# Layer 0's sums read back from the DRAM table instead of completed in SBUF

**Profile.** How to read it: one execution, slowest core, us unless ns; L and a number is a source line. 1 busy time by engine, 2 the same in 40 slices (tenths; PEclk the granted TensorE clock), 3 DMA queues, 4 the chain that set the end, 5 groups by cost and what they waited for, 6 DMA issues and landing times. The chain is left out here.

```text
span 4703.1 us, 43660 instructions
## 1 busy us (share of the span) xinstructions
PE 1643.0 (35%) x11155; PEld 1264.4 (27%) x11155; DVE 2719.7 (58%) x7417; ACT 837.3 (18%) x1563; POOL 3244.6 (69%) x3175
## 2 busy tenths in 40 slices
PE   6825532455555651330115544245554000000000
PEld 1211212455554551330114444234343000000000
DVE  8957764888888886851325242167775666661000
ACT  1001102233332330100001111034443111100000
POOL 0057777777777774677764777777775777767777
PEclk9967766788887885555555555566666555555555
DMA  7031141111111113001000000111121222210000
GB/s 254 15 126 26 28 146 40 39 40 42 40 42 38 42 43 122 24 14 14 14 12 17 24 25 25 26 45 53 53 56 44 59 59 59 59 33 13 13 13 12
DMA packets 152129, 217.11 MB, mean 46 GB/s; under 512 B 57498, under 2 KB 130034, under 8 KB 149874
## 3 DMA queue, kind: packets, MB, share of 16 engines
q1 hardware_dynamic: 46914, 147.30, 8.9%
q0 software_dynamic: 101008, 54.93, 6.8%
q10 hardware_dynamic: 4032, 12.85, 0.7%
HBM read 119.82 MB, written 111.09 MB: 49 GB/s over the span
## 5 line engine op out<-in xcount | busy, mean ns | idle before, releaser
L398 POOL DMA_INDIRECT XS<-x_table,idx_i x784 | 846.6, 1080 | 246.6 <-issue 243.3
L398 POOL DMA_INDIRECT got<-x_table,dst_i x392 | 384.0, 980 | 381.2 <-DMA x_table<-XS 250.1
L401 POOL DMA_INDIRECT x_table<-put,row_i x392 | 397.0, 1013 | 193.1 <-issue 123.4
L398 POOL DMA_INDIRECT XS<-x2s_table,kept x392 | 418.3, 1067 | 124.2 <-issue 124.2
L398 POOL DMA_INDIRECT got<-aug_table,src_i x392 | 402.1, 1026 | 129.9 <-issue 119.2
L401 POOL DMA_INDIRECT pay_table<-put,XS x392 | 402.1, 1026 | 119.5 <-issue 119.5
L401 POOL DMA_INDIRECT out_dram<-XS,kept x392 | 376.5, 961 | 150.0 <-issue 127.2
L909 PE MATMUL J_ps<-hot_lo,hot_hi 128*128 128x392 f16 x1584 | 362.7, 367 | 246.6 <-DVE hot_lo L1357 246.6
L941 PE MATMUL J_ps<-XS 128*128 128x196 f16 x1584 | 185.0, 281 | 439.4 <-PEq L351 439.3
L1095 DVE TENSOR_REDUCE sums<-XS 128x28 f32<-128x896 f32 (+1 forms) x113 | 108.7, 962 | 351.9 <-DMA XS<-x_table,idx_i 338.3
L941 PEld LDWEIGHTS J_ps<-XS 128*128 128x128 f16 x1584 | 156.1, 110 | 456.2 <-issue 450.7
(11 more groups left out here) (395 smaller groups left out, 4942.6 us busy)
## 6 DMA issues: line engine op xcount, KB each, us to landing
XS<-key_rows SPq DMA_DIRECT2D x99, 256.0 KB
x_table<-XS SPq DMA_DIRECT2D x1, 14112.0 KB, 36.8
aug_table<-XS SPq DMA_DIRECT2D x1, 14112.0 KB, 38.1
HD<-in_x_dram SPq DMA_DIRECT2D x2, 6272.0 KB, 21.3
x_table<-in_x_dram SPq DMA_DIRECT2D x1, 12544.0 KB, 54.3
XS<-x_table,idx_i POOLq DMA_INDIRECT x784, 2.4
XS<-x_table SPq DMA_DIRECT2D x28, 448.0 KB, 3.2
out_dram<-XS ACTq DMA_DIRECT2D x28, 448.0 KB, 2.6
```

Source lines behind the costliest of these rows:

```text
L398: return pool.indirect_dma_start(dest, None, table, bass.IndirectOffsetOnAxis(ap=rows, axis=0))
L401: return pool.indirect_dma_start(table, bass.IndirectOffsetOnAxis(ap=rows, axis=0), data, None)
```

**Timings so far.**

| quantity | value |
|---|---|
| time, median of 3 runs | 4704.6 us (4700.86 to 4710.61) |
| profiled execution, own time | 4704.87 us |
| its span | 4703.1 us |
| GpSimd (POOL) busy | 3244.6 us (69%) |
| VectorE (DVE) busy | 2719.7 us (58%) |
| TensorE matmuls (PE) busy | 1643.0 us (35%) |
| ScalarE (ACT) busy | 837.3 us (18%) |
| DMA | 217.11 MB, mean 46 GB/s |

**Task.**

```python
# one graph: N = 100000 nodes, E = 50000 edges (src, dst), 32 features
h = relu(layernorm(x))
x = x + segment_sum(edge_weight[:, None] * (h[dst] - h[src]), src)     # layer 0
h = relu(layernorm(x))
x = x + attention(h, src, dst)       # layer 1: 4 heads, softmax and sum per src
h = relu(layernorm(x))
x = x + edge_mlp_max(h, src, dst, edge_attr)      # layer 2: max per dst
h = relu(layernorm(x))
x = x + normalised_sum(h, src, dst)               # layer 3: sum per dst
```

**Modification.** After its four stores of the quarters, SyncE waits until GpSimd's addition of the carries to `x1_table` has landed and until VectorE has finished reading the old PS (`x1_ready` 5), and reads the table's edge part back into PS in four quarters. VectorE no longer adds the carries in PS; each of its 14 turns waits for the quarter that holds its last column. In PS a row that does not end its segment now stays without its carry; only the rows that end one are selected later. The computation of `row6_i`, `moreS` and `tailS` moves from behind the 14 turns to ahead of them.

```diff
--- before.py
+++ after.py
@@ -316,7 +316,7 @@
         hot_turned, hotT_ready = base_ready, high_hot_ready
         keyrow_free, keyrow_in = sems("keyrow_free"), sems("keyrow_in")
         edges_moved, pay_in = sem("edges_moved"), sems("pay_in", 4)
-        x1_ready, x1_stored = sem("x1_ready"), sem("x1_stored")
+        x1_ready, x1_stored, x1_back = sem("x1_ready"), sem("x1_stored"), sems("x1_back", 4)
         idx4_ready = sem("idx4_ready")
         g4_in = sems("g4_in", 10)
         e_ready, p_ready = sem("e_ready"), sem("p_ready")
@@ -601,6 +601,12 @@
             for q in range(4):
                 sp.wait_ge(x1_ready, q + 1)
                 sp.dma_start(x1v[:, q * 98:(q + 1) * 98, :], PS[:, q * 98:(q + 1) * 98, :]).then_inc(x1_stored, 16)
+
+
+            sp.wait_ge(fix_done, 16)
+            sp.wait_ge(x1_ready, 5)
+            for q in range(4):
+                sp.dma_start(PS[:, q * 98:(q + 1) * 98, :], x1v[:, q * 98:(q + 1) * 98, :]).then_inc(x1_back[q], 16)
 
 
             sv = x2s_table[0:EP, :].rearrange("(p t) f -> p t f", t=T)
@@ -1626,11 +1632,10 @@
             link(v.tensor_copy(fix_x1_row[:, :], fix_f[:, 0:1]))
             dve.sem_inc(fix_ready, 1)
             dve.sem_inc(idx4_ready, 1)
-            dve.wait_ge(x1_stored, 64)
-            for f in range(F):
-                ins = v.scalar_tensor_tensor(out=PS[:, :, f], in0=wholeS[:, :], scalar=carry[:, f:f + 1],
-                                             in1=PS[:, :, f], op0=ALU.mult, op1=ALU.add)
-            link(ins)
+            dest_rows(row6_i[:, :], lastS[:, :], PS[:, :, F + 1], DUMP)
+            link(v.tensor_scalar(moreS[:, :], lastS[:, :], -1.0, 1.0, ALU.mult, ALU.add))
+            link(v.tensor_tensor_scan(tailS[:, ::-1], moreS[:, ::-1], onesT[:, :], 1.0, ALU.mult, ALU.mult))
+            dve.sem_inc(x1_ready, 1)
             chain_end()
 
             def per_head(a):
@@ -1667,15 +1672,10 @@
             dve.sem_inc(score_used, 2)
             for u in range(TURNS):
                 cols = slice(u * 2 * C, (u + 1) * 2 * C)
+                dve.wait_ge(x1_back[min(T - 1, (u + 1) * 2 * C - 1) // 98], 16)
                 layernorm_relu(PS[:, cols, 0:F], own_h[u % 2], 2 * C)
                 give_heads(a_src[:, :, cols], 2 * C)
                 chain_end()
-
-            link(v.tensor_scalar(moreS[:, :], lastS[:, :], -1.0, 1.0, ALU.mult, ALU.add))
-            link(v.tensor_tensor_scan(tailS[:, ::-1], moreS[:, ::-1], onesT[:, :], 1.0, ALU.mult, ALU.mult))
-
-            dest_rows(row6_i[:, :], lastS[:, :], PS[:, :, F + 1], DUMP)
-            chain_end()
 
             read_scores()
             link(v.tensor_tensor(back, a_src, per_head(lastS[:, :]), ALU.mult))
```

**Estimate beforehand.** The prediction took GpSimd's row of 392 layer 1 gathers, not VectorE, as the bound. From 4704.6 us it took off 21.3 for the first gather and added 1 for the reads: 4684 us, range 4677 to 4696.

**Effect.** Run time stayed within half a per cent, down by 0.48%.

The changed kernel takes 4684.65 us (median of 6 runs, 4679.12 to 4691.79), the kernel before 4707.26 us beside it (6 runs, 4700.86 to 4714.31). The ratio is 0.9952, 95% interval 0.9939 to 0.9965: 22.6 us less. The profiled execution took 4679.12 us.

The account below looks back on a forecast made before the run.

Parts of the forecast that it names:

- small term: Gathers of layer 1 beside the four reads: landings come late, a loss of 0 to 2 us, entered as 1.
- GpSimd's gathers bound this stretch, not VectorE: Layer 1's row of 392 gathers on GpSimd is the bound; VectorE's own gain of 26.4 us is worth nothing.
- the 22.21 us were a wait that the additions caused: First gather of layer 1: the 32 additions hold it back; without them gathers run on about 21.3 us earlier.
- the strongest rival: First gather or its new table costs the 22.21 us, reads fill DMA for 18 us: 4722 us; slower had chance 0.03.
- the four reads do not hold the gathers back: Readback beside the gathers: 7.2 MB take about 18 us, GpSimd keeps issuing, only landings come late, 0 to 2 us.
- 21.3 us from the first gather: First gather of layer 1: 22.21 us less the 0.96 of the next one, so gathers run on about 21.3 us earlier.
- all that follows moves with it: Behind layer 1's last gather: everything moves forward with it, from 4704.6 to 4684 us.

**Why the prediction was right, and which small term was not.**

**The main cause.** The kernel became 22.6 us faster (4707.26 to 4684.65 us, ratio 0.9952, interval 0.9939 to 0.9965) because layer 1's first gather on GpSimd is no longer held by the 32 additions on VectorE. Before, it lasted 22.21 us and ended 0.9 us behind the last addition; after, it takes 1.01 us. It is the second input in SBUF that holds it: with the same 32 additions in the same unbroken train, but with one of the two tensors read from PSUM, the first gather took 1.01 us and the kernel 21.4 us less than before (medians, 4682.53 and 4703.97 us), though VectorE's train still lasted 25.86 us.

The Trainium skill (SBUF — State Buffer, section Who interferes with whom) states the rule in these terms: a VectorE instruction with two SBUF inputs contends with a GpSimd instruction that reads SBUF, and one with at most one, outside the two-port modes, does not. The two traces and the run with PSUM agree, 22.21 us against 1.01 us.

**Right: GpSimd's gathers bound this stretch, not VectorE.** The prediction put VectorE's 26.4 us of additions at nothing. In the changed kernel VectorE still idles 274.7 us for gathered rows (before 283.4). When its turns were made to start 14 us later, by waiting for the whole readback, the kernel took 4680.55 us, no longer than with the early start, and the stretch from the scatter of the carries to the last gather grew by 1.8 us. When each addition was awaited before the next, VectorE's additions grew to 30.42 us, and the kernel was still 11.0 us faster than before.

**Right: the 22.21 us were a wait that the additions caused.** This was read from two ends that fell together, and the strongest rival was that a first gather is slow by itself, or because its table has just been written. The rival falls: with the additions in place but awaited one by one the first gather took 1.37 us, with them left out 1.01 us, and the table was written just before in each.

**Right: the four reads do not hold the gathers back.** The prediction expected about 18 us at 407 GB/s, and VectorE to begin near 1910 us. DMA ran at up to 406 GB/s, the first turn began at 1909.81 us, and GpSimd started 14 gathers in the first 17.7 us of the reads, at 0.94 to 1.01 us each but for one of 1.52, which began beside a VectorE instruction with two inputs in SBUF. The reads as a whole took longer than the 18 us: where VectorE waited for all four, the last was there 20.7 us after the first was issued. Without reads and additions the stretch from the scatter of the carries to the last gather took 526.8 us, with the reads 526.5. The whole time is less clear: without reads and additions it was 4676.7 us, 27.3 us less than its own before, where the changed kernel had 22.6 us less. The intervals overlap (0.9926 to 0.9959 and 0.9939 to 0.9965), and the traces put the difference behind the last gather, but a cost of the reads of a few microseconds outside the gathers is not excluded.

One reading behind this step was off. The prediction took 0.84 us of work for each gather beside a store at 417 GB/s, from 7.56 us for nine gathers in a window of 10 us; two of the nine are cut by the window's edges, and every whole one in it takes 0.94 to 0.95 us, the same as elsewhere. That the gathers were not held back there holds all the same.

**The sum, and the term it missed.** The prediction had 21.3 us from the first gather, less 1 us of contention. Measured to the start of the last gather it is 23.85 us: 21.2 from the first gather, 0.5 from the scatter ahead of it, which also ran beside the additions (2.12 us, then 1.62), and 2.1 us over the gathers behind it. So the small term had the wrong sign: in place of a loss of 0 to 2 us there was a gain of about 2.6. The 2.1 us are the same interference on a small scale, as here in the changed kernel:

```profile
1915.45 1.09 DVE L1122 SCALAR_TENSOR_TENSOR HD<-cen,std 128x896 f32<-128x896 f32 x1
1915.83 1.52 POOL L398 DMA_INDIRECT XS<-x_table,idx_i  x1 [0.31 <-issue]
```

Behind the first, 57 gathers before and 53 after last over 1.1 us, and every one of them begins while VectorE runs an instruction with two tensor inputs in SBUF. Over 0.944 us for each, the 391 gathers lose 36.1 us before and 33.9 after. About 0.3 us of the difference lies in two gathers (1.01 and 1.19 us) beside the row and tail operations, which the change moved ahead of the gathers. The prediction left this out.

That the forecast of 4684 us meets the median of 4684.65 so closely is in part luck: the kernel became 22.6 us faster and not 20.3, and the kernel before, in six runs, had its median 2.7 us above the 4704.6 us that the sum started from. Executions of the changed kernel alone spread by 13 us.

**Right: all that follows moves with it.** GpSimd waits the same 69.7 us for VectorE's first results after the last gather, and its first scatter of them comes 23.84 us earlier, as the last gather does.

**What to carry to other kernels.**

When one GpSimd DMA issue is many times longer than its neighbours, look at what VectorE does in that time, not at the DMA. Look above all for VectorE instructions with two tensors in SBUF, issued without a wait between them. Taking one input from PSUM gave here nearly all that moving the work to SyncE's DMA gave, and awaiting each instruction gave half. In a stretch that GpSimd's issues bound, it is such interference, and not VectorE's busy time, that a change to VectorE is worth. The changed kernel still has 33.9 us of it in this row of gathers, most of it from single instructions of the normalisation; no run tried to take that away.

**What the runs showed of the hardware beyond that.**

- In the unbroken train of 32 additions the first gather was held from 1903.76 us until 0.9 us behind the last addition, thus through some 26 of them (26.37 / 32 = 0.82 us for one). The Trainium skill (SBUF — State Buffer, section Summary: rules for kernel authors) says that the second of the two to issue is blocked until the first finishes; here the hold lasted for the rest of the train, not for one instruction. With a wait between the additions each gather took 1.6 us in place of 0.94, a delay shorter than one addition.
- The scatter of the carries, issued 1.1 us into the same train, was hardly held: 2.12 us, and 2.26 with a wait between the additions, against 1.62 in the changed kernel, with the additions left out, and beside the train that read from PSUM. Why it came through and the gather 1.8 us behind it did not is open; no run shows it.
- Reads of 7.2 MB by SyncE, with DMA at up to 407 GB/s, left the pace of GpSimd's gathers as it was: in the kernel whose turns waited for the whole readback, the 17 gathers beside the reads alone took 0.94 to 1.01 us each.
